# Cross-attention and feed-forward block: an own order for the last three steps of a software pipeline

### What does this kernel compute?

```python
def reference(x, ctx, Wq, Wkv, Wo, Ws1, Ws2, W1, W2, Wr):   # x (32,256,256), ctx (32,77,128), 16 heads of 16
    x = x + xattn(layernorm(x), ctx, Wq, Wkv, Wo)
    x = x + ffn(layernorm(x), Ws1, Ws2, W1, W2, Wr)
...
    # ffn, per row
    out_shared = square(relu(xf @ Ws1)) @ Ws2
    top_vals, top_idx = top_k(xf @ Wr, 2)
    rw = softmax(top_vals)
    prob = trunc(einsum('tk,tke->te', rw, onehot(top_idx, 8)))
    # the experts count only where prob is not 0
    out_routed = einsum('ted,te->td', y_of_experts, prob)
```

### What does the change do?

The pipeline's common schedule now ends after step 31 on every engine, and what steps 32 to 34 did is written out in an order of its own for each engine. The last batch's transposed outputs and its attention output go to the bank psA instead of M0. The gaps, until now taken for batches 0 to 30 and then for batch 31, are taken in three parts: 0 to 15, 16 to 29, 30 and 31. The last of them and the exponential over all gaps stand ahead of the last output sums. On TensorE four groups of products with zeros (3, 3, 2 and 2 of 512 columns) go into the bank psS0. The functions called are those of the kernel before.

```diff
 # SyncE
-            schedule(sp, step, 0, NB + 3)
+            schedule(sp, step, 0, NB)
+            for k in range(NB - 3, NB):
+                store_output(Batch(0, k))
 # GpSimd
-            schedule(pool, step, 0, NB + 3)
+            schedule(pool, step, 0, NB)
+            f = Batch(0, NB - 2)
+            scale_y(f)
+            keep_y(f)
+            scale_y(f + 1)
+            keep_y(f + 1)
 # ScalarE
-                act.wait_ge(top_step, 14)
+                act.wait_ge(top_step, 3 * 7)
...
-            schedule(act, step, 0, NB + 3)
+            schedule(act, step, 0, NB)
+            d = Batch(0, NB - 1)
+            y_copied(d - 1)
+            relu(d - 1)
+            logits_copied(d - 1)
+            outputs_copied(d, psA)
+            squares(d - 1)
+            y_copied(d)
+            logits_copied(d)
+            relu(d)
+            squares(d)
             gap_exponentials()
 # VectorE
-                    if isinstance(g.i, int) and g.k == NB - 2:
-                        gaps(0, NB - 1)
...
-            schedule(dve, step, 0, NB + 3)
-            gaps(NB - 1, NB)
+            schedule(dve, step, 0, NB)
+            d = Batch(0, NB - 1)
+            reciprocals(d)
+            outputs(d)
+            output_sums(d - 2)
+            gaps(0, NB // 2)
+            residual(d, psA)
+            y_statistics(d)
+            y_moments(d)
+            output_sums(d - 1)
+            gaps(NB // 2, NB - 2)
+            gaps(NB - 2, NB)
+            output_sums(d)
             weights()
 # TensorE
-            schedule(pe, step, 0, NB + 3)
-            pe.wait_ge(top_step, 20)
+            schedule(pe, step, 0, NB)
+
+            d = Batch(0, NB - 1)
+            pe.wait_ge(logits_ready, NB - 2)
+            y_transposed(d - 1)
+            second_product(d - 2)
+            relu_rows(d - 1)
+            pe.wait_ge(v_copied, NB)
+            outputs_transposed(d, psA)
+            keep_warm(3, psS[0])
+            pe.wait_ge(out_ready, 2 * (NB - 2))
+            relu_transposed(d - 1)
+            attention(d, psA)
+            second_product(d - 1)
+            pe.wait_ge(logits_ready, NB - 1)
+            y_transposed(d)
+            keep_warm(3, psS[0])
+            relu_rows(d)
+            keep_warm(2, psS[0])
+            pe.wait_ge(out_ready, 2 * (NB - 1))
+            relu_transposed(d)
+            keep_warm(2, psS[0])
+            second_product(d)
+            pe.wait_ge(top_step, 3 * 7 + 6)
             pe.wait_ge(out_ready, 2 * NB)
```

More of the change, by code:

```diff
@@ L304, in stack_q, with store_output @@
                 sp.dma_start(qst[0:2 * HR, b.par, 1:NSL:2, :], src[HR:3 * HR, 0:5]).then_inc(qst_in[b.par], DMA)
+            def store_output(g):
+                sp.wait_ge(out_ready, g.at(2, 2))
+                stand_alone(sp)
+                sp.dma_start(out_t[:, bass.ds(g.index(), 1)].rearrange("p n j d -> p (n j) d"),
+                             ost[:, g.par, :, :]).then_inc(out_stored[g.par], DMA)
             def store_maxima(m):
@@ L375, in step @@
                 if g.exists:
[L376 to L379, removed]
+                    store_output(g)
                 if isinstance(c.i, int) and 1 <= c.k <= LATE:
```

### What does the profiler show before the change?

One profiled execution on the slowest core, in us unless ns is written; L12 is line 12 of the kernel. 1 busy time (PEld: TensorE's weight loads), 2 busy tenths in 40 slices (PEclk: granted clock), 3 DMA queues, 4 the chain that ended last, 5 costly groups with the idle time before them and its releaser, 6 DMA issues.

```text
span 431.0 us, 14529 instructions
## 1 busy us (share of the span) xinstructions
PE 401.6 (93%) x4320; PEld 344.1 (80%) x4320; DVE 378.0 (88%) x886; ACT 334.3 (78%) x691; POOL 274.5 (64%) x427
## 2 busy tenths in 40 slices
PE   6867989999999999999999999999999999988772
PEld 3545779888998888888988898888888988877651
DVE  7646899999999999999999999999999999986627
ACT  2545889888888888888888888888888888888521
POOL 4636778888886667766666666667766666622210
PEclk9997999999999999999999999999999999999988
DMA  8564778776676666666656555566666665541001
GB/s 271 132 159 123 179 171 204 185 188 154 172 203 156 153 164 160 162 160 158 151 140 145 139 144 140 141 159 159 161 161 157 151 150 128 128 121 36 26 24 50
DMA packets 131908, 63.20 MB, mean 147 GB/s; under 512 B 39808, under 2 KB 131296, under 8 KB 131872
## 3 DMA queue, kind: packets, MB, share of 16 engines
q1 hardware_dynamic: 130720, 61.71, 56.8%
q10 hardware_dynamic: 1152, 1.05, 0.8%
HBM read 35.04 MB, written 24.81 MB: 139 GB/s over the span
## 4 chain that ended last, share of the span: by engine, by line
PE 85%; DVE 6%; DMA 3%; ACT 2%; issue 2%; SPq 1%; DVEq 0%; ACTq 0%
PE M L1080 20%; PE M L1096 13%; PE psO L1039 12%; PE M L1071 9%; PE psS L1020 9%; PE psA L1051 8%; PE M L1129 6%; PE M L1123 2%; PE psA L1064 2%; PE psA L1065 2%; PE psA L1058 2%; DMA zw<-in_z 1%; DMA X<-in_x 1%; DVE ost L881 1%; ACT ph L559 1%
## 5 line engine op out<-in xcount | busy, mean ns | idle before, releaser
L819 DVE TENSOR_TENSOR pl<-psS,ph 128x512 f16<-128x512 f32 x192 | 120.9, 642 | 17.7 <-ACT psS L561 15.7
L559 ACT ACTIVATE ph<-psS,sscale 128x512 f16<-128x512 f32 x192 | 123.9, 645 | 2.2 <-PE psS L1020 2.1
L561 ACT ACTIVATE psS<-psS,sscale 128x512 f32<-128x512 f32 x192 | 118.6, 618 | 0.0
L828 DVE TENSOR_REDUCE nm<-psA 128x8 f32<-128x616 f32 x128 | 99.3, 775 | 6.3 <-PE psA L1051 5.6
L481 POOL TENSOR_TENSOR kbd<-kth,headmask 128x616 f16<-128x616 f32 (+1 forms) x64 | 76.6, 1218 | 4.1 <-ACT kth L546 1.2
L1039 PE MATMUL psO<-vh,ph 128*128 128x34 f16 (+1 forms) x704 | 73.3, 178 | 2.1 <-DVE pl L819 2.0
L1039 PE MATMUL psO<-vh,pl 128*128 128x34 f16 (+1 forms) x704 | 72.6, 177 | 0.0
L1039 PE MATMUL psO<-vl,ph 128*128 128x34 f16 (+1 forms) x704 | 72.6, 177 | 0.0
L1039 PEld LDWEIGHTS psO<-vh,ph 128*128 128x128 f16 x704 | 60.9, 96 | 6.3 <-DVE pl L819 3.3
L1020 PE MATMUL psS<-qst,kst 128*128 128x256 f16 x352 | 64.7, 273 | 0.0
L463 POOL TENSOR_TENSOR vm<-vf,vmask 128x336 f32<-128x336 f32 x32 | 24.3, 758 | 63.5 <-ACT vf L583 63.1
(11 more groups left out here) (120 smaller groups left out, 793.1 us busy)
## 6 DMA issues: line engine op xcount, KB each, us to landing
qst<-qt_scratch SPq DMA_DIRECT2D x32, 288.0 KB, 3.5
X<-in_x SPq DMA_DIRECT2D x32, 256.0 KB, 4.1
qt_scratch<-qh SPq DMA_DIRECT2D x64, 128.0 KB, 1.9
out<-ost SPq DMA_DIRECT2D x32, 256.0 KB, 2.9
qst<-qt_scratch SPq DMA_DIRECT2D x32, 240.0 KB, 4.3
qt_scratch<-ql SPq DMA_DIRECT2D x32, 128.0 KB, 1.8
zc<-in_zz SPq DMA_DIRECT2D x32, 90.0 KB, 3.7
qst<-mh SPq DMA_DIRECT2D x32, 88.0 KB, 2.7
```

What stands on the lines that cost most here:

```text
L559: nc.scalar.activation(ph[:, e, 0:n, :], src, ACT.Exp, scale=sscale[:, 0:1])
L561: nc.scalar.activation(src, src, ACT.Exp, scale=sscale[:, 0:1]).then_inc(ph_ready, 1)
L819: nc.vector.tensor_tensor(pl[:, e, 0:n, :], psS[e][:, 0:n * S].rearrange("p (n q) -> p n q", n=n), ph[:, e, 0:n, :], ALU.subtract).then_in ...
L828: nc.vector.tensor_reduce(nm[:, t, 8 * h:8 * h + 8].rearrange("p (g h) -> p g h", g=2), src, AX.X, ALU.max, negate=True).then_inc(max_read ...
```

### How long did it take before?

| what | us |
|---|---|
| median of 3 runs | 434.51 (432.39 to 435.39) |
| the profiled execution | 432.82 |
| its span | 431.0 |
| TensorE matmul busy | 401.6 (93%) |
| VectorE busy | 378.0 (88%) |
| ScalarE busy | 334.3 (78%) |
| GpSimd busy | 274.5 (64%) |

### Faster or slower?

Faster: a run takes 1.4% less time than it did.

The changed kernel takes 426.34 us (median, 426.11 to 429.41), beside 434.92 us for the kernel before (now four runs, 432.39 to 435.39). The ratio is 0.9859, with a 95% interval of 0.9819 to 0.9898: 4.4 to 7.9 us less. The span of the profiled execution fell from 431.0 to 424.3 us, by 6.7 us.

The account below looks back on a forecast made before the run. In the last 25 us a chain of short dependent steps, no full engine, sets the end. Terms: -4.9 + 1.8 - 1.7 - 1.7 = -6.5 us, or 428.0 us; with some tenths for VectorE, 428.2 us, 426.0 to 430.8.

Parts of the forecast that it names:

- The bound: In the last 25 us, no engine is full; a chain of short dependent steps sets the end.
- One pass off the path: After the last attention: one feed-forward pass leaves the path, 4.9 us; work moved ahead of that attention gives back 1.8 us.
- VectorE some tenths late: Other gaps, about 4.4 us, fit on VectorE beside TensorE's chain only just; some tenths allowed for coming late.
- The clock, 1.7 us: At the last attention: fuller order holds the granted clock, 0.50 before, and returns 1.7 us; otherwise the time is 429.8 us.
- The end, 1.7 us: Last batch's gaps and the exponential run ahead of the last output sum, not between it and the weights: 1.7 us gone.
- The total: Over the whole kernel: terms sum to -6.5 us, or 428.0 us; forecast 428.2 us with some tenths for VectorE.
- The clock falling early and staying low: Half clock through both passes doubles about 9 us of TensorE work, ending near 437 us; no chance of its own.

### Why was the prediction right, and where its steps were off?

The cause of the gain, stated outright: the drain of the pipeline became 6.71 us shorter, and four parts make it up. Each row gives the time from the last operation that the kernels have in common ahead of the drain (ScalarE's square of batch 29) to the flag.

| kernel | us to the flag | what it shows |
|---|---|---|
| before | 23.41 | |
| before, products with zeros in two holes | 21.73 | the clock: 1.68 |
| changed, feed-forward pass of batch 30 behind the attention again | 18.96 | the last batch's own bank psA instead of the shared M0, 1.01 (by when the attention starts), and the gaps, 1.78 |
| changed | 16.70 | the order: 2.26 |

The changed kernel with the old gaps took 18.48 us, and without the products with zeros 16.69 us. No part alone is the main one; the largest is the work taken off the chain of the last batch, by order and bank together, 3.27 us.

- **The bound.** The forecast was a chain of short dependent steps in the drain, not a full engine. It held: the code up to the drain is the same and reaches it at 405.98 us in both traces, and all of the gain lies behind it.
- **One pass off the path, net 3.1 us (4.9 us gone, 1.8 us given back).** Both sizes were off, and this is the step that failed. A pass of 4.9 us was counted as wholly serial, and 1.13 us of it came back. Batch 31's transposes must wait for the residual, and behind the attention only batch 30's second product is left to fill that wait: they start 2.96 us after the attention's start (409.62 to 412.58). With batch 30's pass behind the attention, that pass's own transposes start after 1.83 us (410.74 to 412.57). So from the start of the attention to the start of the last second product TensorE takes 6.99 us (409.62 to 416.61) instead of 10.73 us (410.74 to 421.47), only 3.74 us less. The work moved ahead was counted at about 4.0 us; in the trace it is 2.92 us (transposes 0.64, rows 1.09, products with zeros 0.81, relu transposed 0.38), and it delayed the attention by only 0.62 us (from 3.02 to 3.64 us after the common operation), not by 1.8. The waiting for the bank, 1.01 us, was mentioned and not priced. The net came out close by luck: 3.74 - 0.62 + 1.01, less the 0.86 us of the next step, is 3.27 us.
- **VectorE some tenths late.** The direction was right, the size too small: with the old order VectorE held up the last output sums by 0.04 us, with the new one by 0.90 us. TensorE gained 3.12 us by the order, and 2.26 us of it reached the end. The gaps of batches 0 to 29, counted at about 4.4 us that should just fit, took 2.69 us (408.53 to 411.22) and 2.52 us (414.61 to 417.13), 5.21 us in all; with those of the last two batches behind them, VectorE was not done before 418.63. In the changed kernel the chain that ends last runs on VectorE alone from the residual at 411.74 us to the last reduction, which ends at 422.33 us.
- **The clock, 1.7 us.** Measured 1.68. The granted clock was 0.50, the 1.2 GHz level of the two, during the last attention of the kernel before, after TensorE had been busy 0.54, 0.33 and 0.32 of the three microseconds ahead; the attention took 3.55 us. With those holes filled by products with zeros the clock stayed at 1.00, the attention took 1.99 us and the transposes behind it 0.60 instead of 0.77 us. The Trainium skill, "TensorE: Matmul & The Clock Gate", Part 1, section "What's actually happening", says that "the default state is throttled, and activity releases the throttle"; the traces agree, 0.50 behind thin work and 1.00 behind full work. Fuller work was named as the reason, and it is: without any product with zeros in the drain the new order kept the clock at 1.00 through the attention as well, and took the same time to the flag, 16.69 us.
- **The end, 1.7 us.** Measured 1.78, with the gaps put back in their old two parts and places. The mechanism held too: the last output sums did not move (12.85 us after the common operation either way), only what stood behind them.
- **The total.** The terms sum to 6.5 us and the traces show 6.71. The forecast of 428.2 us and the measured 426.34 us differ by 1.9 us, more than that. The rest is put down to the scatter of the medians and not to a term, though no run separates it: 20 runs of the kernel before spread from 430.45 to 436.46 us, and the traces reach the drain at 405.98 to 407.72 us.
- **The clock falling early and staying low.** It did not come about: the clock was 1.00 in every stretch from 406 to 421 us of the changed kernel's trace.

### What carries over to other kernels?

When a pipeline drains, its steady order is no longer the best one: list what the last item still needs, and move the work of the item before it into the waits ahead of the last item's long step. Here that and a free bank were worth 3.27 us. The Trainium skill, "Perfetto Trace Analysis", section "Matmuls", says that independent groups should rotate through different PSUM banks; the 1.01 us by which the last attention started later, because its transposes waited for another batch's sums in a shared bank, is what breaking that rule cost in these traces. Before counting a removed step at its full length, ask which wait it had been hiding, and check that the next engine in the chain can keep up: here 0.86 us of what TensorE had gained by the order was lost to a late VectorE.

### What did the runs show of the hardware that was not expected?

- The ten products with zeros in the drain, put in to hold the clock, made no difference. Without them TensorE was busy 0.35 of the microsecond at 413 us and 0.36 of that at 415 us, between fuller ones, and the granted clock was 1.00 up to the last second product.
- Small VectorE steps shrink far less than their data. A reduction over 128x496 took 0.66 us, over 128x256 0.41 us, and over 128x32 still 0.19 us. The split into parts is therefore not free: the gaps of two batches take 1.67 us (417.16 to the output sums at 418.83), and the gaps behind the sums of batch 30 take 4.2 us to the last output sums with either split (414.61 to 418.83, and 415.01 to 419.21 with the old parts), though the new split had already done half of the batches earlier.
